# Four small transfers in a row instead of two in two steps: handing the row maxima to the next group of heads

**Trace summary.** The page is one execution under the profiler, slowest core; times in us unless marked ns, Lnnn a source line. Parts: engine busy times, 40 slices in busy tenths (PEclk is TensorE's granted clock), DMA queues, the critical chain, the costliest instruction groups (busy, mean ns, idle before and its releaser), DMA issues.

```text
span 2569.1 us, 58418 instructions
## 1 busy us (share of the span) xinstructions
PE 2133.7 (83%) x24731; PEld 1219.4 (47%) x24832; DVE 1703.6 (66%) x3811; ACT 1260.4 (49%) x2025; POOL 781.8 (30%) x658
## 2 busy tenths in 40 slices
PE   3558988888797885769789999999999999998964
PEld 1346565655565563334344354444444545444432
DVE  5646475656656455358878788787887878777337
ACT  2414333342424221215666666766667666766723
POOL 2132332414233101162424244243452432412110
PEclk8879999899999987868999999999999999999987
DMA  3201010101001011143323134141331412213063
GB/s 96 66 18 51 18 51 25 59 18 51 20 32 45 7 51 50 50 134 106 92 74 109 43 84 129 45 121 57 84 117 42 117 51 76 76 35 104 30 229 131
DMA packets 131252, 179.28 MB, mean 70 GB/s; under 512 B 8832, under 2 KB 94848, under 8 KB 130992
## 3 DMA queue, kind: packets, MB, share of 16 engines
q1 hardware_dynamic: 128816, 175.02, 22.3%
q10 hardware_dynamic: 2176, 0.52, 0.1%
HBM read 97.40 MB, written 77.59 MB: 68 GB/s over the span
## 4 chain that ended last, share of the span: by engine, by line
PE 62%; DVE 24%; ACT 6%; issue 4%; POOL 2%; DMA 1%; SPq 0%; DVEq 0%; POOLq 0%; ACTq 0%
PE general L882 10%; PE general L573 10%; PE out_of_heads L760 9%; DVE maxima L1408 8%; PE scores L716 6%; PE general L559 4%; PE general L893 4%; PE general L539 3%; PE turned_scores L730 3%; PE out_of_heads L647 3%; PE out_of_heads L657 2%; PE scores L605 2%; PE general L547 2%; DVE probs_turned L1355 1%; PE scores L665 1%
## 5 line engine op out<-in xcount | busy, mean ns | idle before, releaser
L1408 DVE TENSOR_REDUCE maxima<-scores 128x1 f32<-128x512 f32 (+3 forms) x1536 | 793.1, 553 | 237.2 <-PE scores L692 122.9
L1080 ACT ACTIVATE probs_turned<-turned_scores 128x512 f32<-128x512 f32 x1152 | 680.6, 601 | 386.9 <-PE turned_scores L692 203.4
L716 PE MATMUL scores<-k_stacks,q_stacks 59*128 59x512 bf16 (+3 forms) x1536 | 447.4, 338 | 79.5 <-DVE maxima L1408 73.4
L730 PE MATMUL turned_scores<-q_stacks,k_stacks 61*128 61x512 bf16 (+3 forms) x1536 | 438.5, 330 | 2.6 <-ACT probs_turned L1080 2.4
L716 PEld LDWEIGHTS scores<-k_stacks,q_stacks 59*128 59x128 bf16 x1536 | 124.0, 95 | 311.9 <-DVE maxima L1408 247.3
L1716 POOL TENSOR_TENSOR ln_low<-ln 128x512 bf16<-128x512 f32 x128 | 138.3, 1088 | 284.1 <-DVE ln L1390 261.2
L1695 POOL TENSOR_SCALAR ln<-x_for_attention,ln_mean_var,ln_rstd 128x256 f32<-128x256 f32 x104 | 127.9, 1240 | 188.9 <-DVEq L1487 98.4
L1007 ACT ACTIVATE gate_tanhs<-general,feature_vectors 128x512 f32<-128x512 f32 x96 | 66.0, 687 | 204.2 <-PE general L573 200.0
L1631 POOL TENSOR_TENSOR state_low<-state_doubled,state_high 128x2048 bf16<-128x2048 f32 x14 | 57.0, 4068 | 358.8 <-ACT state_high L1013 358.8
L1373 DVE TENSOR_SCALAR reciprocals<-scores 128x16 f32<-128x16 f32 x64 | 11.1, 174 | 226.3 <-PE scores L665 226.3
L760 PE MATMUL out_of_heads<-probs_turned,values_odd_and_heads_out 128*17 128x512 f32 (+3 forms) x1536 | 155.6, 500 | 0.3 <-ACT probs_turned L1080 0.3
(11 more groups left out here) (240 smaller groups left out, 5445.5 us busy)
## 6 DMA issues: line engine op xcount, KB each, us to landing
x_after_attention<-x_residual SPq DMA_DIRECT2D x16, 1024.0 KB, 5.2
x_times_wo<-x_wo_out SPq DMA_DIRECT2D x64, 256.0 KB, 2.1
q_stacks<-q_stack SPq DMA_DIRECT2D x64, 256.0 KB, 4.5
k_stacks<-k_stack SPq DMA_DIRECT2D x64, 256.0 KB, 4.8
x_for_attention<-in_x SPq DMA_DIRECT2D x8, 1024.0 KB, 5.4
x_residual<-in_x SPq DMA_DIRECT2D x8, 1024.0 KB, 5.4
x_for_attention<-x_after_attention SPq DMA_DIRECT2D x8, 1024.0 KB, 5.5
ffn_h<-x_times_wo SPq DMA_DIRECT2D x32, 256.0 KB, 5.9
```

The source lines that it names most:

```text
L716: mx = pe.matmul(bank_s[:, first * P:(first + tiles) * P], QS[at_s:at_s + QROWS, r, i * P:(i + 1) * P], KS[at_s:at_s + QROWS, r, k0 * P:(k ...
L730: ex = pe.matmul(bank_t[:, first * P:(first + tiles) * P], KS[at_t:at_t + KROWS, r, j * P:(j + 1) * P], QS[at_t:at_t + KROWS, r, i0 * P:(i ...
L1080: nc.scalar.activation(PR[:, s % SLOTS, :], TB[s % 2][:, :], ACT.Exp).then_inc(sem["ex_taken"], 1)
L1408: r = dve.tensor_reduce(MP[:, gg % 2, g, at:at + 1], max_bank[m][:, first * P:(first + tiles) * P], AX.X, ALU.max)
```

**Starting point.**

| | us |
|---|---|
| median of 3 runs | 2566.16 |
| the profiled execution's own time | 2570.88 |
| span of its trace | 2569.1 |
| outside the span | 1.8 |
| TensorE busy | 2133.7 (83% of the span) |
| VectorE busy | 1703.6 (66%) |
| ScalarE busy | 1260.4 (49%) |
| softmax steps, from about 1175 to about 2460 | 1285 |

**Task.**

```python
scores = jnp.einsum('bthd,bshd->bhts', q, k) / jnp.sqrt(HD)
scores = scores + alibi[None]
scores = jnp.where(causal[None, None], -jnp.inf, scores)
attn = jax.nn.softmax(scores, axis=-1)
out = jnp.einsum('bhts,bshd->bthd', attn, v)
```

**Change tried.** One function sends the maxima, once for each group, all at `kk = 28`, right behind the copy and ahead of everything else of the step, the exponential too. It uses four transfers instead of two: one for each half of 64 partitions and each part, so that each one writes a single partition of `QS` (16 rows of 128 bf16, 4 KB) and reads 16 partitions of `MR`. The counts of the waits on `mx_sent` go from 32 to 64 with it.

```diff
@@ TensorE, attend: step 0 of a group
-                        pe.wait_ge(sem[f"mx_sent{gg % 2}"], 32 * (gg // 2 + 1))
+                        pe.wait_ge(sem[f"mx_sent{gg % 2}"], 64 * (gg // 2 + 1))
@@ ScalarE
             def max_rows(gg):
                 act.wait_ge(sem["mx_turned"], gg + 1)
                 if gg >= 2:
-                    act.wait_ge(sem[f"mx_sent{gg % 2}"], 32 * (gg // 2))
+                    act.wait_ge(sem[f"mx_sent{gg % 2}"], 64 * (gg // 2))
                 nc.scalar.copy(MR[:, gg % 2, :], turn_bank[gg][0:2 * HEADS * NT, 0:P // 2].bitcast(BF16)
                                ).then_inc(sem["mx_row"], 1)
 
-            def send_max(gg, g):
-                if g == 0:
-                    act.wait_ge(sem["mx_row"], gg + 1)
-                r, at = 2 * (gg % 3), 4 * NT * g
-                act.dma_start(QS[SLOT * g + QROWS:SLOT * g + QROWS + 2, r:r + 2, :].rearrange(
-                    "a r (b c) -> a (r b) c", c=P), MR[at:at + 4 * NT, gg % 2, :]
-                    ).then_inc(sem[f"mx_sent{gg % 2}"], 16)
+            def send_max(gg):
+                act.wait_ge(sem["mx_row"], gg + 1)
+                r = 2 * (gg % 3)
+                for g in range(2):
+                    for n in range(2):
+                        at = 2 * NT * (2 * g + n)
+                        act.dma_start(QS[SLOT * g + QROWS + n:SLOT * g + QROWS + n + 1, r:r + 2, :].rearrange(
+                            "a r (b c) -> a (r b) c", c=P), MR[at:at + 2 * NT, gg % 2, :]
+                            ).then_inc(sem[f"mx_sent{gg % 2}"], 16)
@@ ScalarE, the loop over the steps
                 if kk == 28 and group_in(gg + 1):
                     max_rows(gg + 1)
+                    send_max(gg + 1)
                 fill_softmax(b, k)
                 if 0 <= s < STEPS:
                     exp_unit(s)
-                if kk in (28, 29) and group_in(gg + 1):
-                    send_max(gg + 1, kk - 28)
```

**Forecast.** TensorE sets the pace, VectorE in places, and ScalarE follows with little slack. Stalls of 61.4 us plus 6 us for the clock make 67 us on the median 2566.2: 2633 us, 2.6% slower, range 2600 to 2675.

**Effect.** New time over old: 1.0302, so slower.

| | us | against before, same chip |
|---|---|---|
| before, 6 runs | 2567.55 (2563.31 to 2573.95) | |
| after, 6 runs | 2643.98 (2637.34 to 2654.23) | 1.0302 [1.0282, 1.0322] |
| the profiled execution of after | 2651.77, span 2649.9 | before: 2570.88, span 2569.1 |

The change makes the kernel 3.0% slower: 76.4 us between the medians, 77.5 by the ratio, 80.8 between the two spans. The forecast was 67 us on top of before, and 2633 in the range 2600 to 2675. Direction, place and mechanism are as forecast. Its size is 10 us short: the clock cost about twice what was forecast, a cause that the prediction didn't have took about 10 us, and the ordinary issues were some 6 us cheaper than forecast, which hid a part of that.

A forecast was written before the change was run, and what follows sets the result against it.

The forecast's parts named there:

- The queue of ScalarE is in order, and the exponential behind an issue waits for its end: On ScalarE at each handover: four issues ahead of e28 take 2.60 us, so e28 starts at t+3.01, not t+0.47.
- e28: ScalarE's exponential of step 28, t being the copy's start (line 1092): forecast to start at t+3.01 and end at t+3.61.
- e29: ScalarE's exponential of step 29, behind e28: forecast to end at t+4.11, and q31 (turned scores of step 31) needs it.
- The rival that follows that rule: Sends at the handovers: issues hold nobody, e28 starts where it did, time stays at 2566 us; chance 0.05.
- About 0.6 us of slack: At each handover: e28 may be late by about 0.6 us before TensorE notices, at the turned scores of step 30.
- The sum by classes of groups: TensorE's delay by group's place: first 11.2, second 11.1, third and fourth 25.2, six at the ends 13.9; together 61.4 us.
- The price of an issue, 0.62 us: On ScalarE's queue: each new send's issue takes 0.62 us like the old, four take 2.60 us with gaps.
- Long issues: On ScalarE's queue: the only directly adjacent pair took 1.89 us together, set aside as the queue's first use.
- every send behind a send takes 1.23: Rival on ScalarE's queue: last three issues cost 0.61 us more each, 57 us more, 2690 us and above; chance 0.07.
- nearest in kind: Issue price of the new form: taken as the old sends' 0.62 us, for same tiles, engine and element type.
- The clock, 6 us: TensorE's granted clock after the new stalls: some 8 falls of 0.8 us each, 6 us together.
- The landing costs nothing: Sent rows before step 0 of the next group: land by t+4.7, needed at t+8.8 + 2.1; nothing won or lost.

The follow-up runs named there:

- the kernel with old-form sends: Changed kernel with its four sends ahead of e28 in the old form (two partitions of q_stacks, half the columns each): 2633.56 us, ratio 1.0244 to before.
- filling the stall: Changed kernel, with TensorE repeating the maxima's matmul of step 30 six times before it waits for the exponential: 2633.03 us, ratio 1.0253 to before.

**Why the prediction was right, and where its size was off.**

- *The queue of ScalarE is in order, and the exponential behind an issue waits for its end* (from the earlier trace rows). The reading of those rows left out that e28 itself held ScalarE there: started at 1275.30, it lets e29 go at 1275.80 at the earliest by the 0.50 us of the earlier trace rows, not at 1275.71. The send still explains the last 0.19 us, so the conclusion stands, on less than it seemed. It is shown by the kernels tried: e28 0.1 us behind the fourth issue in after, e29 0.04 behind it with four behind e28, and 17, 3 and 0 us for two, one and none ahead. By the Trainium skill (DMA: Bandwidth & Descriptors, section "Issuing engines are not separate DMA queues") the time to initiate a DMA is usually small relative to the DMA itself. Here it is not small: 0.51 to 0.61 us for the issue of 4 KB, which is on the path, against 1.8 us to landing, which is waited for by nobody. The rival that follows that rule fell.
- *About 0.6 us of slack.* Right: one issue ahead costs 0.1%, two cost 0.7%.
- *The sum by classes of groups.* Where a handover has neither a long issue nor a fall of the clock, its length over before (from one copy to the next in both traces) is, for the kernel with old-form sends, 1.82, 1.60 and 2.04 us in the first, second and third group; in the fourth, where both kernels have a fall, it is mostly 2.1. Forecast were 1.86, 1.58, 2.10 and 2.10. The swallowing of a part of the stall by VectorE's wait in the first group is there. In after itself it is 1.67 in the first and 1.89 in the third group, since its issues are shorter; its second and fourth groups have no handover free of both.
- *The price of an issue, 0.62 us.* Mis-sized for the new form: 0.51 where it stands alone or first, 0.61 directly behind another, and the first comes at t+0.29 instead of t+0.37. e28 is at t+2.82 at best instead of t+3.01. 31 x 0.19 = 6 us off the forecast of 61.4, so 55.
- *Long issues.* The prediction put the pair of the earlier trace rows down to the first use of the queue. It was right to leave the pair aside: the first send of all took 1.23 to 1.24 us in each of the three kernels with the old form. (It is the first of the pair that is long, not the second as the prediction read it; and in the new form the first took 0.6.) The rival "every send behind a send takes 1.23" fell. What failed is the step that gave all issues of the new form one price because it was "nearest in kind" to the old: issues of the new form are held by loads of code, up to 1.96 us, and those of the old form are not. e28 comes at t+3.15 in the mean over the handovers of after and at t+2.82 at best, which is 31 x 0.33 = 10 us that the sum did not have.
- *The clock, 6 us.* Half of what it was. The number of falls was within what was forecast (23 stretches at the lower level against 13, 18 in the second trace), but together they are 45 to 55 us longer, and filling the stall gives 12 us back. The step that was mis-sized: the prediction took falls of 0.8 us each and held that most stalls were too short to bring one. At 1881.48 the last matmul ahead of such a stall started; it ended like this (order of time, then stretches with the columns of the earlier trace rows):

```profile
1883.71 0.39 PE L730 MATMUL turned_scores<-q_stacks,k_stacks 61*128 61x512 bf16 x1 [1.85 <-ACT probs_turned L1080]
```

```profile
1884.00:1885.00 1.00, 1.00 (x21) 0.72 (x21) 0.83 (x2) 0.80 (x3) 0.00 (x0) 1.00 0.00 0
1885.00:1886.00 1.00, 1.00 (x8) 0.00 (x0) 1.00 (x4) 0.54 (x1) 0.00 (x0) 0.52 0.00 0
1886.00:1887.00 1.00, 1.00 (x12) 0.37 (x10) 1.00 (x3) 0.00 (x0) 0.00 (x0) 0.50 0.00 0
1887.00:1888.00 1.00, 1.00 (x16) 0.77 (x14) 1.00 (x4) 0.58 (x2) 0.00 (x0) 0.50 0.00 0
```

  After an idle time of 1.85 us the engine is back at full work with 21 matmuls in the next whole microsecond at 2.4 GHz, and the granted clock falls to 1.2 GHz behind it, in the midst of dense work: 8 to 16 matmuls in each microsecond. The fall costs where TensorE has most to do. Before, the same followed a wait of 2.01 us.
- *The landing costs nothing.* Right. Median time to landing is 1.8 us, the longest 3.3. The last packet of a handover moves at t+3.9 in the mean and at t+4.7 at the latest, and no step 0 comes before t+9.

The terms as measured: 55 for the stall, 10 for long issues, 12 for the clock, together 77, where 61.4 and 6 were forecast. Only the 12 is a difference between two kernels; 55 and 10 come from the forecast's own sum with the measured starts of e28 put in. That the forecast came as near as 10 us owes something to luck, since its ordinary issues were priced 6 us too high, and that made up for a part of the 16 us (10 for long issues, 6 for the clock) that it lacked. The clock's term is the least certain. Filling the stall may count some long issues in its 12. On the other side TensorE's busy time in the softmax steps rose by 30 us, of which the separated pairs are some 9 (about 0.3 us of line 716 alone at 30 places, an estimate from the handover above) and the rest slower matmuls. Part of that rest replaces idle time which was there anyway. So the clock's share lies between 8 and 21 us. The executions point to the lower half: among the 26 of after the time rises by 1.9 us for each 0.001 that the mean granted clock is lower, and the mean of after is 0.926 where that of before is 0.932, which makes 11 us, an estimate. (The two traces of after, at 0.920 and 0.923, show more low time than its typical execution has.)

Nothing tried here beats the kernel before; four sends, one behind each exponential, equals it.

**What to carry to other kernels.**

A DMA issue occupies the queue of the engine that issues it; ask what stands behind it in the program and how much slack that has, and place several issues behind several instructions, so that each issue runs beside one, instead of putting them in a row. Here transfers in smaller pieces were free off the path and cost their issue on it. When a change puts idle time like this into dense TensorE work, count the clock's falls as a term of its own (here about a sixth of the whole), and look at the longest of an issue's durations, not at the median alone.

**What was not expected of the hardware.**

- The issue of a send took 0.51 us alone or first and 0.61 directly behind another in the new form, 0.62 to 0.65 in the old: half the rows made it little shorter.
- An issue of a transfer with 16 packets besides its rows was held until a 16 KB packet of code had ended, plus 0.31 to 0.39 us, in 87 of 192 cases where the two met (up to 1.96 us in all), and never took over 0.7 us otherwise (0 of 576). All 87 were the second or a later send of a handover (87 of 136); the first was never held (0 of 56). With 2 packets besides its rows no later send was held so (0 of 65).
- The first send of all took 1.23 us in the old form, twice the others, and 0.59 to 0.62 us in the new.
- Idle time of 1.3 to 2.5 us of TensorE at 31 places about doubled the time at the lower clock (44 to 99 and 89 us in two traces), and matmuls in the idle time took it back to 44.
